# One write for both copies of the scaled values, moments by the aggregation instruction, idle products in image 0, and new instruction orders in a vision transformer block

### What is the reference?

```python
h = tok(x)                                   # 128 images, 197 tokens, 192 values
# layer 1: Wq, Wk, Wv (12, 192, 16)
y = layernorm(h)
scores = einsum('bhqe,bhke->bhqk', q, k) * 16 ** -0.5
probs = softmax(scores, axis=2)              # over the queries
ctx = einsum('bhqk,bhke->bhqe', probs, v)
h = h + ctx.reshape(128, 197, 192) @ Wo + bo
# layer 2: qkv_w (192, 3 * 12 * 64)
y = layernorm(h)
q, k = layernorm(q, q_norm_w, q_norm_b), layernorm(k, k_norm_w, k_norm_b)
attn = softmax(einsum('bhqd,bhkd->bhqk', q * 64 ** -0.5, k))
o = gates(y)[..., None] * (attn @ v)         # 2 shared heads, 2 of 10 routed heads
h = h + o.reshape(128, 197, 768) @ proj_w + proj_b
```

### Which lines change?

It has five parts.

- `ctx_` on VectorE: the scaled values of four heads were written twice, into both halves of 32 columns, by two operations for each token chunk; one operation with a broadcast dimension writes both halves.
- `moments` on VectorE: mean and variance were put together from the two halves of the statistics by six small operations in three dependent steps; now `bn_aggr` makes them for each chunk, and two small operations finish them. A row's moments take two signalled steps.
- The zeroing of `pT[96:128]` moves from VectorE's last `prep` to a new fourth `prep` of GpSimd, behind a small memset; ScalarE's second exponentials in image 0 wait for it.
- TensorE gets products of a zeroed operand (128x198 fp16) whose results are overwritten: 46 ahead of the token weights, and in image 0 10 before `tok`, 24 before `x1T`, 6 before the first `qk1`, 10 before the first `s1`, 8 before the first `ctx`. They stand ahead of the wait for the operands.
- The tables of all four engines are new: other banks and another interleaving, throughout the run.

```diff
+IDLE_FIRST = 46
+IDLE_BEFORE = {"tok": 10, "x1T": 24, "qk1": 6, "s1": 10, "ctx": 8}
...
# TensorE, start of the table
-tok@0 x1T@7 qk1@0 s1@67 s1@45 qk1@3 v1@2 tok@1 s1@67 qk1@0 s1@34 s1@12 s1@56 x1T@0 ctx@7 qk1@0 ctx@4 ctx@3 s1@56 s1@12 qk1@0
+tok@0 x1T@1 qk1@0 qk1@7 s1@56 s1@34 v1@2 tok@1 qk1@0 s1@56 s1@12 s1@34 s1@56 x1T@7 ctx@0 qk1@7 qk1@1 ctx@2 ctx@3 s1@45 s1@67
...
# VectorE, start of the table
-fold tok prep prep prep x1T prep prep prep qk1 prep fold s1 s1 qk1 tok s1 qk1 s1 ctx s1 s1 x1T ctx ctx qk1 cl cl fold cl s1
+fold prep tok prep prep prep x1T prep prep qk1 prep fold s1 s1 qk1 tok s1 qk1 s1 ctx s1 s1 ctx x1T ctx qk1 cl cl cl fold s1
...
# GpSimd, start of the table
-root1 nx1l h1b prep root1 prep nx1l prep h1b root2 nx2l root1 sq sq nx1l sq sq sq sq h2b bias bias bl bias bias h1b root2 bl
+root1 nx1l prep prep h1b prep root1 nx1l prep h1b root2 nx2l root1 h2b nx1l sq sq sq sq sq sq bias bias bl bias h1b root2
...
+                if n == 3:
+                    pool.wait_ge(s_const, QK_READY)
+                    link(nc.gpsimd.memset(ordered[:], 0.0))
+                    nc.gpsimd.memset(pT[96:128], 0.0).then_inc(s_values, 1)
+                    pool.wait_ge(s_values, PADDED2)
...
+            def idle_products(o, count):
+
+                for _ in range(count):
+                    mm(o[:, 0:TP], idle_x[:, 0:128], idle_x[:])
+
+            pe.wait_ge(s_idle, 1)
+            idle_products(banks[:, 7, :], IDLE_FIRST)
             pe.wait_ge(s_pw, 1)
...
             def x1T_(img, _):
                 wait_room(pe, img, "x1T", 0)
+                if img == 0:
+                    idle_products(psum(img, "x1T", 0), IDLE_BEFORE["x1T"])
                 pe.wait_ge(*s_x[0].at(img, 1))
...
                 if img == 0:
                     act.wait_ge(s_const, ROWS_READY)
+                    act.wait_ge(s_values, PADDED2)
...
+            V.memset(idle_x[:], 0.0).then_inc(s_idle, 1)
...
-                    V.memset(pT[96:128], 0.0)
...
-                halves = stats[n][:].rearrange("p c (o s) -> p c o s", o=2)
-                V.tensor_tensor(both[n][:], halves[:, :, 0, 1:3], halves[:, :, 1, 1:3], op=ALU.add)
-                step(V.tensor_tensor(apart[n][:], halves[:, :, 0, 1], halves[:, :, 1, 1], op=ALU.subtract), img, name, 2)
-                V.tensor_scalar(negmean[n][:], both[n][:, :, 0], -0.5, None, ALU.mult)
-                V.tensor_scalar(vare[n][:], both[n][:, :, 1], 1.0 / D, LN_EPS, ALU.mult, ALU.add)
-                step(V.tensor_tensor(apart[n][:], apart[n][:], apart[n][:], op=ALU.mult), img, name, 3)
-                V.scalar_tensor_tensor(vare[n][:], apart[n][:], 0.25, vare[n][:], ALU.mult, ALU.add).then_inc(s_mv[layer].up(), 1)
+                for c in range(2):
+                    last = V.bn_aggr(both[n][:, c, :], stats[n][:, c, :])
+                step(last, img, name, 2)
+                V.tensor_scalar(negmean[n][:], both[n][:, :, 0], -1.0, None, ALU.mult)
+                V.tensor_scalar(vare[n][:], both[n][:, :, 1], LN_EPS, None, ALU.add).then_inc(s_mv[layer].up(), 1)
...
-                    for half in range(2):
-                        last = V.tensor_tensor(vs1[0:n, c, hs, E1 * half:E1 * half + E1],
-                                               v1[0:n, c, E1 * GROUP * g:E1 * GROUP * (g + 1)].rearrange("p (h e) -> p h e", h=GROUP),
-                                               rsum1[0:n, c, hs].unsqueeze(2).to_broadcast([n, GROUP, E1]), op=ALU.mult)
+                    last = V.tensor_tensor(vs1[0:n, c, hs].rearrange("p h (a e) -> p h a e", a=2),
+                                           v1[0:n, c, E1 * GROUP * g:E1 * GROUP * (g + 1)].rearrange("p (h a e) -> p h a e", h=GROUP, a=1).to_broadcast([n, GROUP, 2, E1]),
+                                           rsum1[0:n, c, hs].unsqueeze(2).unsqueeze(3).to_broadcast([n, GROUP, 2, E1]), op=ALU.mult)
                 last.then_inc(s_vs.up(), 1)
```

More of the change, by code:

```diff
@@ L43 @@
 TOKENS_READY, LAYER1_READY, QK_READY, ROWS_READY = 1, 2, 3, 4
-VALUES_READY, OUTPUT_READY = 1, 2
+VALUES_READY, OUTPUT_READY, PADDED2 = 1, 2, 3
 HIGH_LAYER1, HIGH_VALUES, HIGH_OUTPUT = 4, 7, 9
@@ L159 @@
[L159 to L197, removed]
@@ L198 @@
-st@23 st@01 st@67 st@45 st@23 gT@0 sm@1 sm sm o2@7 o2@6 gb@7 gb@5 o2@4 gb@3 proj@0
+tok@0 x1T@1 qk1@0 qk1@7 s1@56 s1@34 v1@2 tok@1 qk1@0 s1@56 s1@12 s1@34 s1@56 x1T@7 ctx@0 qk1@7 qk1@1 ctx@2 ctx@3 s1@45 s1@67
+v1@0 wo@2 tok@3 qk1@2 s1@45 x2T@3 qk@0 qk@1 s1@67 qk@0 qk@5 qk@4 qk@3 s1@12 s1@67 x1T@0 ctx@5 ms@4 ms ms qk1@3 rstd@4 qk1@2
+rstd@1 rstd@0 rstd@3 ctx@6 ctx@7 s1@01 s1@34 v2@5 v1@6 wo@7 tok@5 rstd@7 v2@6 qk1@0 v2@1 rstd@2 v2@3 s1@67 s2@45 x2T@1 s2@23
+s2@45 s2@67 qk@0 qk@1 s1@23 s2@45 s2@01 qk@6 qk@7 qk@4 nmT@5 qk@6 st@01 st@23 st@45 st@01 st@23 st@45 sm@7 sm s1@01 s1@23
@@ new lines @@
+x1T@4 sm ctx@5 ms@6 ms ms gT@4 qk1@0 o2@1 o2@7 rstd@6 qk1@4 gb@7 rstd@3 rstd@6 rstd@2 gb@1 ctx@0 ctx@3 o2@7 s1@56 s1@12 gb@0
+v2@3 v1@7 wo@3 tok@0 rstd@3 v2@5 qk1@4 v2@7 rstd@6 v2@5 s1@23 s2@01 proj@7 x2T@6 s2@01 s2@23 s2@45 qk@7 qk@6 s1@01 s2@23
+s2@45 qk@7 qk@6 qk@2 nmT@7 qk@3 st@45 st@67 st@01 st@45 st@67 st@01 sm@2 sm s1@01 s1@45 x1T@3 sm ctx@6 ms@7 ms ms gT@3 qk1@0
+o2@1 o2@2 rstd@7 qk1@1 gb@0 rstd@5 rstd@4 rstd@7 gb@3 ctx@2 ctx@5 o2@0 s1@67 s1@34 gb@2 v2@5 v1@0 wo@5 tok@2 rstd@0 v2@5
+qk1@1 v2@0 rstd@7 v2@6 s1@45 s2@23 proj@0 x2T@7 s2@23 s2@45 s2@01 qk@6 qk@7 s1@23 s2@45 s2@01 qk@6 qk@7 qk@4 nmT@5 qk@6
@@ new lines @@
+st@01 st@23 st@45 st@01 st@23 st@45 sm@7 sm s1@01 s1@23 x1T@4 sm ctx@5 ms@6 ms ms gT@4 qk1@0 o2@1 o2@7 rstd@6 qk1@4 gb@7
+rstd@3 rstd@2 rstd@6 gb@1 ctx@0 ctx@3 o2@7 s1@56 s1@12 gb@0 v2@3 v1@7 wo@3 tok@0 rstd@3 v2@5 qk1@4 v2@7 rstd@6 v2@5 s1@23
+s2@01 proj@7 x2T@6 s2@01 s2@23 s2@45 qk@7 qk@6 s1@01 s2@23 s2@45 qk@7 qk@6 qk@2 nmT@7 qk@3 st@45 st@67 st@01 st@45 st@67
+st@01 sm@2 sm s1@01 s1@45 x1T@3 sm ctx@6 ms@7 ms ms gT@3 qk1@0 o2@1 o2@2 rstd@7 qk1@1 gb@0 rstd@5 rstd@4 rstd@7 gb@3 ctx@2
+ctx@5 o2@0 s1@67 s1@34 gb@2 v2@5 v1@0 wo@5 tok@2 rstd@0 v2@5 qk1@1 v2@0 rstd@7 v2@6 s1@45 s2@23 proj@0 x2T@7 s2@23 s2@45
@@ new lines @@
+s2@01 qk@6 qk@7 s1@23 s2@45 s2@01 qk@6 qk@7 qk@4 nmT@5 qk@6 st@01 st@23 st@45 st@01 st@23 st@45 sm@7 sm s1@01 s1@23 x1T@4 sm
+ctx@5 ms@6 ms ms gT@4 qk1@0 o2@1 o2@7 rstd@6 qk1@4 gb@7 rstd@3 rstd@2 rstd@6 gb@1 ctx@0 ctx@3 o2@7 s1@56 s1@12 gb@0 v2@3
+v1@7 wo@3 tok@0 rstd@3 v2@5 qk1@4 v2@7 rstd@6 v2@5 s1@23 s2@01 proj@7 x2T@6 s2@01 s2@23 s2@45 qk@7 qk@6 s1@01 s2@23 s2@45
+qk@7 qk@6 qk@2 nmT@7 qk@3 st@45 st@67 st@01 st@45 st@67 st@01 sm@2 sm s1@01 s1@45 x1T@3 sm ctx@6 ms@7 ms ms gT@3 qk1@0 o2@1
+o2@2 rstd@7 qk1@1 gb@0 rstd@5 rstd@4 rstd@7 gb@3 ctx@2 ctx@5 o2@0 s1@67 s1@34 gb@2 v2@5 v1@0 wo@5 tok@2 rstd@0 v2@5 qk1@1
@@ new lines @@
+v2@0 rstd@7 v2@6 s1@45 s2@23 proj@0 x2T@7 s2@23 s2@45 s2@01 qk@6 qk@7 s1@23 s2@45 s2@01 qk@6 qk@7 qk@4 nmT@5 qk@6 st@01
+st@23 st@45 st@01 st@23 st@45 sm@7 sm s1@01 s1@23 x1T@4 sm ctx@5 ms@6 ms ms gT@4 qk1@0 o2@1 o2@7 rstd@6 qk1@4 gb@7 rstd@3
+rstd@2 rstd@6 gb@1 ctx@0 ctx@3 o2@7 s1@56 s1@12 gb@0 v2@3 v1@7 wo@3 tok@0 rstd@3 v2@5 qk1@4 v2@7 rstd@6 v2@5 s1@23 s2@01
+proj@7 x2T@6 s2@01 s2@23 s2@45 qk@7 qk@6 s1@01 s2@23 s2@45 qk@7 qk@6 qk@2 nmT@7 qk@3 st@45 st@67 st@01 st@45 st@67 st@01
+sm@2 sm s1@01 s1@45 x1T@3 sm ctx@6 ms@7 ms ms gT@3 qk1@0 o2@1 o2@2 rstd@7 qk1@1 gb@0 rstd@5 rstd@4 rstd@7 gb@3 ctx@2 ctx@5
@@ new lines @@
+o2@0 s1@67 s1@34 gb@2 v2@5 v1@0 wo@5 tok@2 rstd@0 v2@5 qk1@1 v2@0 rstd@7 v2@6 s1@45 s2@23 proj@0 x2T@7 s2@23 s2@45 s2@01
+qk@6 qk@7 s1@23 s2@45 s2@01 qk@6 qk@7 qk@4 nmT@5 qk@6 st@01 st@23 st@45 st@01 st@23 st@45 sm@7 sm s1@01 s1@23 x1T@4 sm ctx@5
+ms@6 ms ms gT@4 qk1@0 o2@1 o2@7 rstd@6 qk1@4 gb@7 rstd@3 rstd@2 rstd@6 gb@1 ctx@0 ctx@3 o2@7 s1@56 s1@12 gb@0 v2@3 v1@7 wo@3
+tok@0 rstd@3 v2@5 qk1@4 v2@7 rstd@6 v2@5 s1@23 s2@01 proj@7 x2T@6 s2@01 s2@23 s2@45 qk@7 qk@6 s1@01 s2@23 s2@45 qk@7 qk@6
+qk@2 nmT@7 qk@3 st@45 st@67 st@01 st@45 st@67 st@01 sm@2 sm s1@01 s1@45 x1T@3 sm ctx@6 ms@7 ms ms gT@3 qk1@0 o2@1 o2@2
@@ new lines @@
+rstd@7 qk1@1 gb@0 rstd@5 rstd@4 rstd@7 gb@3 ctx@2 ctx@5 o2@0 s1@67 s1@34 gb@2 v2@5 v1@0 wo@5 tok@2 rstd@0 v2@5 qk1@1 v2@0
+rstd@7 v2@6 s1@45 s2@23 proj@0 x2T@7 s2@23 s2@45 s2@01 qk@6 qk@7 s1@23 s2@45 s2@01 qk@6 qk@7 qk@4 nmT@5 qk@6 st@01 st@23
+st@45 st@01 st@23 st@45 sm@7 sm s1@01 s1@23 x1T@4 sm ctx@5 ms@6 ms ms gT@4 qk1@0 o2@1 o2@7 rstd@6 qk1@4 gb@7 rstd@3 rstd@2
+rstd@6 gb@1 ctx@0 ctx@3 o2@7 s1@56 s1@12 gb@0 v2@3 v1@7 wo@3 tok@0 rstd@3 v2@5 qk1@4 v2@7 rstd@6 v2@5 s1@23 s2@01 proj@7
+x2T@6 s2@01 s2@23 s2@45 qk@7 qk@6 s1@01 s2@23 s2@45 qk@7 qk@6 qk@2 nmT@7 qk@3 st@45 st@67 st@01 st@45 st@67 st@01 sm@2 sm
@@ new lines @@
+s1@01 s1@45 x1T@3 sm ctx@6 ms@7 ms ms gT@3 qk1@0 o2@1 o2@2 rstd@7 qk1@1 gb@0 rstd@5 rstd@4 rstd@7 gb@3 ctx@2 ctx@5 o2@0
+s1@67 s1@34 gb@2 v2@5 v1@0 wo@5 tok@2 rstd@0 v2@5 qk1@1 v2@0 rstd@7 v2@6 s1@45 s2@23 proj@0 x2T@7 s2@23 s2@45 s2@01 qk@6
+qk@7 s1@23 s2@45 s2@01 qk@6 qk@7 qk@4 nmT@5 qk@6 st@01 st@23 st@45 st@01 st@23 st@45 sm@7 sm s1@01 s1@23 x1T@4 sm ctx@5 ms@6
```

(39 more changed lines are left out.)

88 lines of the change are left out of this document (41 added, 47 removed).

### What did one profiled run look like?

How to read it: one execution, slowest core, us unless ns; L and a number is a source line. 1 busy time by engine, 2 the same in 40 slices (tenths; PEclk the granted TensorE clock), 3 DMA queues, 4 the chain that set the end, 5 groups by cost and what they waited for, 6 DMA issues and landing times.

```text
span 753.7 us, 25054 instructions; the slowest of 8 cores (752.1 to 753.7 us)
## 1 busy us (share of the span) xinstructions
PE 694.4 (92%) x9720; PEld 587.6 (78%) x9720; DVE 570.3 (76%) x1644; ACT 550.4 (73%) x1621; POOL 417.4 (55%) x544
## 2 busy tenths in 40 slices
...
## 3 DMA queue, kind: packets, MB, share of 16 engines
...
## 4 chain that ended last, share of the span: by engine, by line
PE 76%; ACT 9%; DVE 6%; POOL 5%; issue 3%; DMA 1%; SPq 0%; POOLq 0%; ACTq 0%; DVEq 0%
PE banks L686 73%; ACT p L1032 3%; ACT parts L988 2%; ACT xn L988 2%; PE banks L723 2%; POOL qkb L663 2%; POOL qkn L658 1%; POOL parts L619 1%; POOL rstd L603 1%; ACT qkc L1044 1%; DMA ident<-in_ident 1%; POOL oT L677 1%; DVE pT L1188 1%; PE banks L861 0%; DVE nmax L1239 0%
## 5 line engine op out<-in xcount | busy, mean ns | idle before, releaser
L1032 ACT ACTIVATE p<-banks,nmax 99x197 f32<-99x197 f32 x384 | 157.0, 434 | 2.3 <-DVE nmax L1239 2.2
L658 POOL TENSOR_TENSOR qkn<-qkn,ln_b 128x396 f32<-128x396 f32 x96 | 88.8, 939 | 94.7 <-DVE qkn L1332 94.7
L686 PE MATMUL banks<-qkb 64*99 64x197 f16 x2304 | 128.9, 249 | 2.8 <-POOL qkb L663 2.2
L1239 DVE TENSOR_REDUCE nmax<-banks 99x4 f32<-99x788 f32 x96 | 92.1, 976 | 41.3 <-PE banks L686 41.3
L686 PEld LDWEIGHTS banks<-qkb 64*99 64x99 f16 x2304 | 106.6, 123 | 12.3 <-issue 5.3
L663 POOL TENSOR_TENSOR qkb<-qkn,qkb 128x396 f16<-128x396 f32 x96 | 89.8, 945 | 10.2 <-ACT qkb L1052 10.0
L686 PE MATMUL banks<-x2T,wqkc 128*128 128x198 f16 (+1 forms) x960 | 92.8, 251 | 1.9 <-DVE x2T L1275 1.1
L1338 DVE TENSOR_REDUCE nmax<-banks 99x4 f32<-99x788 f32 x96 | 89.3, 971 | 0.8 <-PE banks L686 0.6
L686 PEld LDWEIGHTS banks<-x2T,wqkc 128*128 128x128 f16 (+1 forms) x960 | 82.0, 98 | 6.9 <-issue 1.3
L1032 ACT ACTIVATION_READ_ACCUMULATOR p<-banks,nmax 99x1 f32 x384 | 83.1, 217 | 0.0
L652 POOL TENSOR_TENSOR sq<-qkc 128x396 f32<-128x396 f32 x96 | 78.6, 847 | 5.2 <-ACT qkc L1044 5.2
(11 more groups left out here) (159 smaller groups left out, 1439.1 us busy)
## 6 DMA issues: line engine op xcount, KB each, us to landing
...
pT<-in_wk SPq DMA_DIRECT2D x1, 1152.0 KB, 14.5
...
```

What stands on the lines that cost most here:

```text
L658: nc.gpsimd.tensor_tensor(normed, normed, ln_b[:].unsqueeze(2).to_broadcast([128, 2, TP]), op=ALU.add).then_inc(s_qkb.up(), 1)
L686: return nc.tensor.matmul(o, l, r, start=first, stop=last)
L1032: last = nc.scalar.activation(p1[0:TC, h, c, :], o[0:TC, j, c * T:c * T + T], ACT.Exp, bias=nmax1[:, c, h:h + 1], accum_out=sum1[:, c, h:h ...
L1239: V.tensor_reduce(nmax1[:, :, 2 * n:2 * n + 2].rearrange("p c h -> p h c"), pair(img, "s1", n)[0:TC, :, 0:2 * T].rearrange("p h (c q) -> p ...
```

### How fast was the old version?

| what | before |
|---|---|
| median of 3 runs | 756.64 us (756.53 to 779.15) |
| the profiled execution's own time | 755.51 us |
| its span on the slowest core | 753.7 us (cores 752.1 to 753.7) |
| TensorE (PE) busy | 694.4 us, 92% |
| VectorE (DVE) busy | 570.3 us, 76% |
| ScalarE (ACT) busy | 550.4 us, 73% |
| GpSimd (POOL) busy | 417.4 us, 55% |
| chain that ended last | PE 76%, ACT 9%, DVE 6%, POOL 5%, issue 3% |

### Faster or slower?

Run time went down by 1.6%.

The changed kernel takes 744.48 us (median of 4, 742.57 to 745.04) against 756.73 us before: a ratio of 0.9836, 95% interval 0.9822 to 0.985, so 12.2 us less. Medians are of all executions of a run; the ratios leave out those in which the cores of one die ran slower, at a lower granted clock.

What follows compares the result with a forecast made beforehand. TensorE was taken to set the pace in the middle, so gains had to come from the fill: 4.6 us clock, 3 us zeroing of pT, 4 us waits, together 11.6 us off 756.6, giving 745 us, between 733 and 757 us.

Steps and rivals of the forecast that it cites:

- the middle gains nothing: Middle of the run, 224 to 700 us: TensorE sets the pace, so lighter VectorE work and the new order bring nothing.
- the idle products give back half of the 9.2 us: Fill, 50 to 90 us: idle products raise TensorE's granted clock and recover 4.6 us of 9.2 us.
- the zeroing of pT is worth 3 us off VectorE: Fill: a 4.00 us piece of the chain on VectorE runs beside it on GpSimd, counted as 3 us.
- shorter moments and the new order take perhaps 4 us: Fill: about 4 us off TensorE's 21 us of waits for split normalised values and layer-1 copies.
- the way to a slower kernel: Some 13 middle images: TensorE waits 1.3 us more in each, 17 us, giving 772 us; slower by over 2% 0.04.
- the two wrong terms: Fill: the clock term of 4.6 us and the term of 4 us from shorter moments and the new order.

### Why the total was right and two of its terms were wrong

The main cause of the 12.2 us: the new orders need the new moments, and together they start the pipeline earlier. With only the old moments put back into the changed kernel, the whole gain was gone (756.5 us, 12.0 us more); the new orders alone made the kernel before slower (760.4 us, 4.1 us more); everything but the orders gave 6.0 us. The gain over the kernel before lies in the fill: the first result came at 150.2 us instead of 163.4 us, and from there to the twelfth the kernels took 456.0 and 456.2 us. The 12.0 us of the moments lie only in part there: with the old ones in the new orders, the first result came 5.8 us later, and the stretch from the first to the twelfth took 5.6 us longer.

Why the moments matter: the new orders place them beside GpSimd's long operations on the queries and keys, and there the first VectorE operation of a step, 99x2 or 99x4 elements and 0.16 us alone, can last until GpSimd's operation ends. The old moments have three dependent steps, and in one middle image each met such an operation: 1.29, 0.86 and 0.79 us. In the mean the six operations took 2.35 us, against 1.16 us in the order before. The new ones have two steps, the aggregation is not held (0.15 to 0.18 us in all 64), and the sum is 1.17 us, held step included. With GpSimd's long operations cut to 8 of 198 columns, which leaves the output wrong, the old moments came to 1.17 us as well, and the first to the twelfth result took 456.2 us, the pace of the changed kernel. The Trainium skill, SBUF — State Buffer, section "SBUF: two separate sides", says that VectorE and GpSimd share one pair of ports as a lock for a whole instruction: the one that comes second waits, if the VectorE operation reads two tensors from SBUF or runs in a mode with two ports. The trace agrees: the sum of the two halves of the statistics lasted up to 1.29 us, and the aggregation, which reads one tensor, was not held. The `negmean` operation reads one tensor too and was held, 1.02 us in one image; no run shows in which mode it ran.

Point by point:

- That the middle gains nothing, because VectorE has room to spare there: the middle did not change, but the reason failed. TensorE's busy share does not price VectorE's work. With the old moments in the new order TensorE was busy 413.76 of 416 us in the middle (224 to 640 us, about ten images), and still issued 6006 products where the changed kernel issued 6074 and the kernel before 6073: 68 products fewer, 4.7 us at the changed kernel's 68.4 ns each, of which only 1.8 us shows as more idle time. The results bear it out, 461.6 us from the first to the twelfth against 456.0. The chain of waits showed what the busy share hid:

```profile
by line: PE banks L696 97.5%; PE banks L742 1.9%; PE banks L926 0.7%; PE banks L888 0.2%
```

```profile
by line: PE banks L696 36.8%; issue 13.9%; DVE nmax L1267 9.2%; DVE qkn L1359 8.2%; DVE both L1232 3.3%; DVE rsumT L1388 3.0%; ACT p L1059 2.9%; DVE stats L1228 2.9%; DVE negmean L1234 2.3%; DVE on L1404 2.2%; DVE ctxT L1412 1.9%; DVE vs L1
```

  These are the shares of the chain by line from 380 to 424 us, first in the changed kernel, then with the old moments: TensorE's products hold it alone in the one, in the other VectorE stands in it.
- That the idle products give back half of the 9.2 us lost to the low clock between 50 and 90 us, 4.6 us: this step failed. It took time at the low clock for time on the path. Without the idle products the kernel took 743.3 us, no more than the 744.5 us with them. They did raise the clock, but in another place and to no use: TensorE's first 40 products took 7.0 us instead of 13.4, but a load of weights then took their place in the chain. VectorE's first work on these weights began only 1.0 us earlier, and layer 1's transposed input was copied at 35.5 us against 35.6. Where the term was counted the clock still fell to 0.50, between 50 and 60 us. By the forecast's own working (busy time times the missing share of the clock), the stretch from 50 to 90 us lost 5.3 us after the change and 6.3 us without the idle products: most of what was gained there came with the rest of the change.
- That the zeroing of pT is worth 3 us off VectorE: right, with it back there the kernel took 747.6 us, 3.2 us more.
- That shorter moments and the new order take perhaps 4 us of TensorE's waits in the fill: the place was right and the size was not. With nothing from the idle products, this term has to carry about 9 us (12.2 less 3.2). It was read off two waits of TensorE, 14.5 us for the split values and 6.5 us for the layer-1 copies (`qk`). The first hardly moved (14.1 us), and the second fell to 2.1 us. A third, 6.7 us for the folded input (`xs`), was left out of the sum and fell to 2.2 us. The idle products cover parts of waits; without them the three are 13.0, 3.5 and 3.3 us. The rest can't be read off single waits, and the parts can't be added singly: the moments are worth 12.0 us in the new orders.
- That the way to a slower kernel is a new order that makes TensorE wait in each middle image: that risk was real and smaller. The orders alone lost 3.9 us from the first result to the twelfth, 0.35 us an image, and 3.0 us behind it, and won 2.6 us ahead of it.

That the total came out right is luck: the two wrong terms cancelled, 4.6 us that did not come, and some 5 us more than forecast from the order with the moments. How the 6.0 us of everything but the orders divide between the zeroing, the moments and the rest was not tried.
